# A transformer block on one core: the order of a few VectorE and TensorE stages around the folding of the attention weights

**Profiler page.** The page is one execution under the profiler, slowest core; times in us unless marked ns, Lnnn a source line. Parts: engine busy times, 40 slices in busy tenths (PEclk is TensorE's granted clock), DMA queues, the critical chain, the costliest instruction groups (busy, mean ns, idle before and its releaser), DMA issues.

```text
span 133.9 us, 3852 instructions
## 1 busy us (share of the span) xinstructions
PE 122.1 (91%) x1381; PEld 98.8 (74%) x1381; DVE 113.8 (85%) x378; ACT 109.6 (82%) x176; POOL 106.5 (80%) x98
## 2 busy tenths in 40 slices
PE   5969988899779699999999999999999999999980
PEld 5959766678469477777686877886787877888970
DVE  0799999999999799999998795895995998797970
ACT  4079899989995689999929989999979979999700
POOL 4397669999999999998593999987989989888000
PEclk9977999999999999999999999999999999999999
DMA  4998004578996999999995999898999999999935
GB/s 131 265 306 301 0 0 78 105 142 165 114 253 127 194 125 203 191 137 205 185 156 114 192 131 192 168 139 151 205 139 206 230 160 216 193 143 215 266 111 158
DMA packets 76386, 22.47 MB, mean 168 GB/s; under 512 B 67856, under 2 KB 76048, under 8 KB 76368
## 3 DMA queue, kind: packets, MB, share of 16 engines
q1 hardware_dynamic: 75616, 21.71, 90.0%
q10 hardware_dynamic: 752, 0.52, 1.3%
HBM read 3.35 MB, written 2.10 MB: 41 GB/s over the span
## 4 chain that ended last, share of the span: by engine, by line
PE 64%; DVE 25%; issue 3%; DMA 2%; ACT 2%; POOL 1%; DVEq 0%; ACTq 0%
DVE fst L637 8%; PE banks L1057 6%; PE banks L1047 6%; PE banks L1048 6%; PE banks L1021 6%; PE banks L1023 6%; PE banks L1022 5%; PE banks L942 4%; PE banks L937 4%; PE banks L938 4%; PE banks L857 3%; DMA x_sb<-x_dram 2%; DVE xT_lo L586 2%; DVE x_sb L655 2%; PE banks L886 2%
## 5 line engine op out<-in xcount | busy, mean ns | idle before, releaser
L363 POOL TENSOR_TENSOR e_split<-e,e_split 128x1024 f16<-128x1024 f32 x33 | 70.2, 2135 | 9.3 <-ACT e L538 7.0
L538 ACT ACTIVATE e_split<-banks,nbias,amax 128x1024 f16<-128x1024 f32 (+7 forms) x32 | 25.5, 846 | 5.2 <-DVE nbias L768 5.1
L764 DVE TENSOR_REDUCE nmax<-banks 128x1 f32<-128x1024 f32 (+7 forms) x32 | 22.9, 749 | 7.7 <-PE banks L1024 7.7
L538 ACT ACTIVATE e<-banks,nbias,amax 128x1024 f32<-128x1024 f32 (+7 forms) x32 | 25.6, 854 | 0.0
L637 DVE BATCH_NORM_STATS2 fst<-e 128x6 f32<-128x512 f32 x32 | 20.4, 678 | 0.0
L1047 PE MATMUL banks<-u_hi,eT 128*128 128x129 f16 x144 | 19.6, 220 | 0.0
L1048 PE MATMUL banks<-u_lo,eT 128*128 128x128 f16 x144 | 19.6, 219 | 0.0
L455 ACT ACTIVATE e<-banks 128x512 f32<-128x512 f32 x32 | 17.2, 593 | 1.6 <-PE banks L887 1.6
L463 ACT ACTIVATE e_split<-e 128x1024 f16<-128x1024 f32 x16 | 17.0, 1060 | 0.4
L937 PE MATMUL banks<-w_hi,eT 128*128 128x128 f16 x112 | 15.5, 219 | 1.5 <-DVE x_sb L655 1.5
L1021 PE MATMUL banks<-xT_hi,qT_hi 128*128 128x512 f16 (+3 forms) x48 | 15.6, 326 | 0.3 <-ACT e L538 0.3
(11 more groups left out here) (171 smaller groups left out, 311.3 us busy)
## 6 DMA issues: line engine op xcount, KB each, us to landing
x_sb<-x_dram SPq DMA_DIRECT2D x4, 256.0 KB, 4.7
x_sb<-x_dram SPq DMA_DIRECT2D x2, 512.0 KB, 7.1
eT<-e_split SPq DMA_TRANSPOSE x64, 3.4
out_dram<-x_sb SPq DMA_DIRECT2D x4, 256.0 KB, 3.2
w_sb<-w_dram SPq DMA_DIRECT2D x1, 775.0 KB, 7.9
out_dram<-x_sb SPq DMA_DIRECT2D x1, 512.0 KB, 3.6
w_sb<-w_dram SPq DMA_DIRECT2D x1, 256.0 KB, 5.3
out_dram<-x_sb ACTq DMA_DIRECT2D x1, 256.0 KB, 3.0
```

The lines of the kernel that those rows point to most:

```text
L363: nc.gpsimd.tensor_tensor(e_split[:, buf, 1, 0:width(k)], e32[:, buf, 0:width(k)], e_split[:, buf, 0, 0:width(k)], ALU.subtract).then_inc( ...
L538: last = nc.scalar.activation(to[:, P * first:P * (first + i + 1)], scores_of(a, first, i + 1), ACT.Exp, bias=nbias[:, a % S_BUFS, s:s + 1 ...
L764: seq.mark(nc.vector.tensor_reduce(nmax[:, k % S_BUFS, s:s + 1], scores_of(k, first, i + 1), axis=AXX, op=ALU.max, negate=True))
```

**Timings so far.**

| | before |
|---|---|
| median of 3 executions, us | 137.84 |
| lowest, highest, us | 135.81, 138.02 |
| profiled execution, us | 135.88 |
| its span in the profile, us | 133.9 |
| TensorE busy, share of the span | 122.1 us, 91% |
| VectorE busy | 113.8 us, 85% |
| ScalarE busy | 109.6 us, 82% |
| GpSimd busy | 106.5 us, 80% |
| chain that ended last, by engine | TensorE 64%, VectorE 25% |

**Computes.**

```python
def reference(x, ...):                          # x: 4 x 1024 x 128, float32
    xn = layernorm(x)
    # attention: weights with a low-rank addition, then a normalisation over all tokens
    xa = xn @ (W_attn + lora).T                 # 128 -> 384
    xa = (xa - mean(xa)) * rsqrt(var(xa) + 1e-5) * gamma + beta
    q, k, v = split(xa)
    y = softmax(causal(q @ k.T / sqrt(128))) @ v
    y = y @ W_proj.T @ (W_proj + lora).T
    # feed-forward with ternary weights, 128 -> 512 -> 128
    h = gelu(xn @ ternary(W_fc).T)
    f = layernorm(h) * ln_w + ln_b
    return x + y + f @ ternary(W_proj_ffn).T
```

**Modification.** VectorE: in units 5, 6 and 7 the add of unit k - 5 stands ahead of the statistics of unit k, where it stood behind them. In unit 8 the weight maxima stand ahead of the add of unit 3, where they stood behind it. From unit 9 on the order is as before. TensorE: the matmul that spreads the maxima stands behind the down products of unit 4, where it stood ahead of them. No instruction is added or removed.

```diff
@@ VectorE
                         weight_scales()
                     if k == 10:
                         weights_low()
-                    f_stats(k)
-                    back(k - AHEAD)
-                    if k == 8:
-                        weight_maxima()
+                    if k < 8:
+                        back(k - AHEAD)
+                        f_stats(k)
+                    else:
+                        f_stats(k)
+                        if k == 8:
+                            weight_maxima()
+                        back(k - AHEAD)
                 elif kind == "att":
@@ TensorE
                 if kind == "ffn":
                     ffn_up(2 * k, 2 * k + 1)
-                    if k == 9:
-                        maxima_across()
                     if k == AHEAD:
                         high_weight_products(0)
                         high_weight_products(1)
@@
                         back(k - AHEAD)
                     if k == 8:
                         folded_weights()
+                    if k == 9:
+                        maxima_across()
                 elif kind == "att":
```

**Outcome.** Faster: a run takes 1.6% less time than it did.

The changed kernel takes 134.03 us (median of 6 executions, 133.96 to 134.5); the kernel before, run beside it, 136.44 us (median of 6, 135.81 to 138.02; it includes the three of the table above). The ratio is 0.984 with a 95% interval of 0.981 to 0.988: 1.6% faster. It leaves out executions that ran in a slower state, so it is not quite the quotient of the two medians. The profiled executions took 135.88 us before and 134.01 us after, with spans of 133.9 and 132.0 us.

A forecast was written before the change was run, and what follows sets the result against it. The prediction took VectorE to bound the kernel where the change acts; savings of about 0.6 and 0.5 us, plus 0.2 us, made 137.84 - 1.3 = 136.5 us, range 134.0 to 138.0 us.

The forecast's parts named there:

- the first add could move to about 35.65 us: TensorE's wait for the first add: start moves from 36.97 to about 35.65 us, removing nearly all of 1.5 us.
- TensorE would run 1.3 us earlier: TensorE after the first add: runs some 1.3 us earlier because nearly all of its 1.5 us wait goes.
- an add behind the maxima would cover about 0.6 of the 0.79 us trip over TensorE: VectorE's wait for the spread maxima: an add of 0.60 us removes about 0.6 of 0.79 us idle.
- the f_arg of unit 7, moved 0.6 us later to 41.65 us: VectorE's eight-column f_arg: waits only some 0.2 us for GpSimd's subtraction ending at 41.8 us, saving another 0.5 us.
- The feared slip behind that gap: f_arg 0.15 us late is held a whole subtraction, 2.1 us; kernel takes 138.8 us; slower by over 2% given 0.06.
- the next f_arg: VectorE's next f_arg, meeting GpSimd's subtractions from 52.50 us: may gain or lose up to 1.4 us, entered as 0.2.
- TensorE's lead is not the end: Until the attention's first row maxima: VectorE is full behind TensorE's lead, so only what VectorE saves counts.
- The sum: VectorE's savings: about 1.1 us from maxima wait and f_arg, plus 0.2 for the next f_arg; 1.3 us taken off.

**Why the kernel became 1.6% faster, and where the forecast went wrong.**

**The main cause.** Two paths arrive at the attention together, and the change shortened both by the same 1.9 us. On VectorE the first row maxima moved from 69.14 to 67.22 us, above all because f_arg, the instruction of eight columns that VectorE writes after every fourth unit, became short twice; on TensorE the score products behind the first exponentials moved from 72.99 to 71.06 us, because two waits for VectorE all but went. Savings on one of the paths brought at most 0.3 us.

- VectorE's path, from the traces before and after: f_arg of unit 7 took 0.84 us and now 0.23 (0.61 saved); the idle time for the spread maxima fell from 0.79 to 0.27 us (0.52); f_arg of unit 11 took 1.37 us and now 0.27 (1.10); the f_arg of unit 15 gave 0.20 back (1.24 to 1.44), and the first add starts about 0.1 us later than the statistics that stood in its place (35.56 to 35.68). 0.61 + 0.52 + 1.10 - 0.20 - 0.1 = 1.93 us.
- TensorE's path: waits of 1.47 us for the first add and 1.31 us for the maxima became 0.21, 0.17 and 0.27 us, 2.13 us less; 1.93 of them reach the score products.
- The paths are tied: the last f_arg, of unit 15, ends with GpSimd's last subtraction ahead of the attention, and that subtraction waited 1.39 us for a ScalarE copy before. ScalarE's own idle times of 0.19 to 0.25 us from 52 to 66 us are waits for TensorE. With TensorE's lead the subtraction ended at 66.76 in place of 68.68 us; in the run that gave VectorE alone a lead it had not moved.

The stretch from the f_arg of unit 3, ahead of which nothing was changed, to the score products shows this, in one trace of each kernel, apart from what the executions differ by later:

| kernel | stretch, us | ratio of times |
|---|---|---|
| before | 41.20 | 1 |
| the whole change | 39.28 | 0.984 |
| only the first add moved | 41.17 | 0.998 |
| only the adds moved | 41.18 | 1.002 |
| only the maxima and their matmul moved | 41.21 | 0.9995 |
| old order, f_arg of unit 11 beside an idle GpSimd | 41.19 | 1.003 |
| whole change, three small instructions more on VectorE | 41.22 | 0.998 |
| old order, f_arg column by column | 40.90 | 0.996 |
| whole change, f_arg column by column | 40.55 | 0.995 |

**What makes f_arg long or short.** It is an instruction of 128x8 on VectorE. With GpSimd idle it took 0.23 us; where it came while GpSimd was in a 128x1024 subtraction (2.1 us) it ended within 0.1 us of the end of that subtraction: started at 53.30 us it took 1.37, at 52.88 us 1.82, and 0.11 us behind the start of one it took 2.04 us. The Trainium skill, page "Advanced Engine Details and Errata", section "VectorE Performance Modes", says that "GPSIMD instructions and 2p Vector instructions will interfere/block eachother". By the Trainium skill's table in that section a 2p instruction uses two read ports, with source and destination in SBUF and outer dimensions that are both even, or both odd, above one and equal. The traces agree for the eight columns, and eight instructions of one column each were not held (1.06 us together at all four places). That f_arg is held by GpSimd is shown by a run in which the old order stayed and only GpSimd waited for it: 0.23 us in place of 1.37. That it is the shared access to memory that holds it rests on the Trainium skill; no run here shows it.

**Neither path alone.**

- With the adds part of the change alone (the adds of units 0 to 2 ahead of the statistics of units 5 to 7), VectorE's scales came 0.42 us earlier, but the f_arg of unit 11 came 0.35 us behind the start of a subtraction and waited for its end, as before: ratio 1.002 (0.9996 to 1.005).
- With the maxima part alone (the weight maxima ahead of an add, the spreading matmul behind the down products), TensorE's wait for the maxima went, and it waited 0.92 us later for a bank that VectorE frees behind that same f_arg: ratio 0.9995.
- With the whole change and three small instructions more on VectorE, the f_arg of unit 11 came 0.39 us later, was held 1.87 us, and TensorE gave back 1.23 us at that bank: ratio 0.998 (0.995 to 1.001). This is the changed order without the free f_arg, and the gain is gone. What made VectorE late there is open: the three instructions themselves fitted into a pause.
- With the old order and that f_arg freed by a wait on GpSimd, VectorE was 1.1 us ahead at first; it lost 0.3 us waiting for a ScalarE result and the rest when the last f_arg came 0.11 us behind the start of a subtraction and was held for 2.04 us, while TensorE kept its waits of 1.47 and 1.31 us: ratio 1.003 (0.9998 to 1.006). What so long a VectorE lead would bring if it were kept to the end, no run shows; TensorE's idle time of 0.32 us ahead of the score products bounds it.
- With f_arg column by column in the old order the four f_arg took 0.33 us less, the score products came 0.30 us earlier and that idle time was gone; in the new order the four took 1.19 us more than in the changed kernel, and the score products came 1.27 us later.

**The forecast, step by step.**

- That the first add could move to about 35.65 us and TensorE would run 1.3 us earlier: it did (35.68 us; down products at 36.35 in place of 37.63 us).
- That an add behind the maxima would cover about 0.6 of the 0.79 us trip over TensorE: 0.52.
- That the f_arg of unit 7, moved 0.6 us later to 41.65 us, would wait only 0.2 us for the subtraction that ends at 41.8 us, 0.5 us saved: it started at 41.64 us and the next statistics 0.50 us earlier (42.28 to 41.78). The feared slip behind that gap, to 138.8 us, did not come in the changed kernel. Where later f_arg slipped so, in the runs with 1.87 and 2.04 us, the kernel was no slower than before.
- That the next f_arg "may gain or lose up to 1.4 us", entered as 0.2 us: **this is the term that was mis-sized.** It gained 1.10 us. The rows of before were enough to place it: it started at 53.30 us, the two savings ahead of it come to 1.1 us, and 52.2 us lies ahead of the subtraction of 52.50 us, not in it. An average over a gain and a loss stands for a case that does not occur.
- That TensorE's lead is not the end and only VectorE's saving counts: too narrow. TensorE before had no idle row between 45.38 us and the 0.32 us at 72.99 us, so without its own 2 us VectorE's saving could have brought 0.3 us at most.
- The sum was 1.3 us, where the traces have 1.9 us and the ratio of 0.984 makes 2.1 us of 136.44. The time itself, 136.5 us, was 2.5 us too high: 1.4 us of that come from the base, since the first three executions of before had a median of 137.84 us and all six 136.44 us; 0.6 us from the sum, in which the mis-sized term is 0.9 us too small and smaller terms take 0.3 us back; and 0.5 us are the difference between the profiled executions and the medians (1.9 and 2.4 us). That 134.03 us still lies within the stated 134.0 to 138.0 us, by 0.03 us, is luck: the width was meant for the spread of the executions, and not for these errors.

**What to carry to other kernels.**

A short VectorE instruction that has to wait for the end of a long GpSimd instruction costs by its place against a gap: place it on both engines' timelines, and after each saving place the next one again, since here 0.2 us early was worth 1.1 us and 0.3 us late took it all back. Where two engines arrive at a stage together, look for idle rows on both; here removing the waits of one showed nothing, or 0.3 us, until the other's went too. The gain hangs on 0.2 us between f_arg and a subtraction, so it is fragile: with three further small instructions it was gone, by a delay whose origin is open.

**What was not expected of the hardware.**

- Eight VectorE instructions of one column took 1.06 us together, one every 0.13 us, against 0.23 us for one of eight columns beside an idle GpSimd.
- Between two subtractions that followed each other without a visible pause VectorE's held instruction got its turn: before, f_arg came at 41.01 us and was through at 41.85 us, at the end of a subtraction at about 41.80; after, it came at 41.64 us and was through within 0.23 us. Neither waited for the next subtraction.
- In four of the traces (the maxima part alone, the new order with single columns, the three further instructions, the waiting GpSimd) TensorE waited 1.1 to 1.2 us at about 120.7 us for a transposing DMA, which it does neither in the trace of before nor of after; for these runs the score products at 72 us are a surer measure than the time of the profiled execution. Whether this makes up the spread of the executions (135.4 to 138.8 us for the kernel before), and whether the changed kernel is spared it for good (133.96 to 134.5 us), stays open.
